# A three-layer graph network: the neighbour sum as two float32r parts instead of one float32 product

## The chip, the cores and the metric

The kernel runs on one core of one Trainium2 chip. The metric is the device time of one execution in microseconds (us). Before the change the median of three runs is 287.69 us (287.55 to 288.91).

## The reference, cut to what matters

The input is `x` (64 graphs, 128 nodes, 128 features) and an adjacency `adj` of zeros and ones (64 x 128 x 128). Three layers share the gate weights:

```
h = relu(layernorm(x))
for i in range(3):
    m    = einsum('bnd,de->bne', h, weight[i])
    aggr = einsum('bst,bsd->btd', adj != 0, m)      # sum over the neighbours
    gi, gh = aggr @ w_ih.T + b_ih, h @ w_hh.T + b_hh
    r = sigmoid(i_r + h_r);  z = sigmoid(i_z + h_z)
    n = tanh(i_n + r * h_n)
    h = (1 - z) * n + z * h
return x + h
```

## The kernel before, in words

**Tiles.** Four graphs make a group (16 groups), so a tile is 128 partitions by 512 columns. The state is held turned: features on the partitions, the nodes of four graphs on the columns. Layer weight and input weight are multiplied into one matrix `v` for each layer at the start, so a step is: sum the rows of the old state over the neighbours (`ps_g`, `aggregate`, L903), and then six gate products, three of the state and three of the sum (`product`, L910 to L912).

**Number format.** Each gate product takes its operands as two float32r parts, a rounded one (`_hi`) and the rest (`_lo`), and adds three products of 128 x 512: hi·hi, hi·lo, lo·hi. ScalarE makes each `_hi` by a copy, VectorE or GpSimd each `_lo` by a subtraction. The neighbour sum alone is in plain float32: four matmuls of 128 x 128 for a step, one for each graph. In the profile such a float32 matmul shows as two records of weight load and two of matmul, so a step has eight of each; a float32r matmul shows as one of each. The rows of the state are the stationary operand, the mask (`mask_all`, ones and zeros) the moving one.

**The rows for the sum.** In layers 1 and 2 TensorE turns the state back into rows (`transpose_state`, L855, into `ps_t`) and ScalarE copies them out (`take_transposed`, L505, tile `nat`, ring of three). In layer 0 the normalised rows (`relu_nat`) are there already. The first three groups (g < TURNED) get the turned state of layer 0 by TensorE, the later ones by a bounce through DRAM.

**Order.** A step is one (layer, group); there are 48, in the list `order`. Every engine walks through slots 0 to 49; in slot `s` the gates of step `s` are made, the end of step `s-1` (update gate, candidate, new state) and preparations for later steps. Slots 11 to 28 are three rounds of a loop of six slots. Every queue is written by hand and is served strictly in that order:

- TensorE in slot `s`: transposes marked "own", the state's candidate product (`ps_hn`), transposes marked "early", the reset products (`ps_r`), the neighbour sum of step `s+1`, transposes marked "late", then the products `ps_in` and `ps_z`.
- VectorE in slot `s`: statistics, mask and squares of groups to come; `difference(s-1)` (L719); `reset_product(s)` (L706), which waits for the gate `r` of step `s`; the place `first_states_lo("early")`; `aggregate_lo` (L697) of step `s+1`; `new_state(s-1)` (L725); `candidate_input(s)` (L712); the place `first_states_lo("late")`.
- ScalarE in slot `s`: update gate of `s-1`; `take_transposed` of the "own" and "early" steps; half of a normalisation (L489); `transferred_hi`; `reset_gate(s)` (L529); `aggregate_hi` (L523); `take_transposed` of the "late" steps; the other half; `state_hi` (L569); candidate (L554).
- GpSimd in slot `s`: `update(s-1)` (L393), `transferred_lo`, the inverse deviation, the residual, `state_lo` (L399).

A transpose is "early" if the sum that needs it stands in the same slot, "late" if it stands in the next. By the functions `transpose_slot` and `aggregate_slot`, the steps of layer 1 and 2 whose transpose is early are 3, 4, 6, 44, 46 and 47, in slots 2, 3, 5, 43, 45 and 46: three while the pipeline fills and three while it empties. The other 26 are late.

Of the kernel before, what the change touches and what calls it, by code (L numbers as in the profile page):

```python
# [6 lines left out]
def gnn_residual_kernel(nc, x, adj, weight, w_ih, w_hh, b_ih, b_hh, out):  # L7
# [13 lines left out]
    ALU = mybir.AluOpType  # L21
    ACT = mybir.ActivationFunctionType

    B, N, D = x.shape
# [33 lines left out]

    STATISTICS, NORMALISE, SQUARES, TAKE = 8, 6, 4, 2
    THIRD = {STATISTICS: 1, NORMALISE: 2, SQUARES: 3, TAKE: 4}

    STORE_SQUARES = 4

# [19 lines left out]
    with ctx:  # L85
# [9 lines left out]


        x_all = sb("x_all", [P, B * D])
        mask_all = sb("mask_all", [P, B * N])
        adj_raw = [sb(f"adj_raw{p}", [P, PER, N], i32) for p in range(2)]
        out_rows = [sb(f"out_rows{p}", [P, COLS]) for p in range(2)]  # L100
        x_squares = [sb(f"x_squares{p}", [P, COLS]) for p in range(2)]
# [19 lines left out]
        var_eps = [sb(f"var_eps{p}", [P, PER]) for p in range(2)]  # L121
        rstd = [sb(f"rstd{p}", [P, PER]) for p in range(2)]
        relu_nat = [sb(f"relu_nat{p}", [P, COLS]) for p in range(2)]
        relu_squares = [sb(f"relu_squares{p}", [P, COLS]) for p in range(2)]

        nat = [sb(f"nat{k}", [P, COLS]) for k in range(RING)]
        g_hi = [sb(f"g_hi{k}", [P, COLS], f32r) for k in range(RING)]
        g_lo = [sb(f"g_lo{k}", [P, COLS], f32r) for k in range(RING)]
        r_sb = [sb(f"r{k}", [P, COLS]) for k in range(RING)]
# [33 lines left out]
        bn_done, stats_done, var_done, rstd_done = sem("bn_done"), sem("stats_done"), sem("var_done"), sem("rstd_done")  # L163
        mean_negated, shift_done = sem("mean_negated"), sem("shift_done")
        centred, relu_done, h0_done = sem("centred"), sem("relu_done"), sem("h0_done")
        mask_done, early_mask_done = sem("mask_done"), sem("early_mask_done")
        relu_squares_made, h_squares_made, squares_ready = sem("relu_squares_made"), sem("h_squares_made"), sem("squares_ready")

        transposed = layer_sems("transposed")
        nat_done = layer_sems("nat_done")  # L170
        h_hi_done, h_lo_done = layer_sems("h_hi_done"), layer_sems("h_lo_done")
        aggregated = layer_sems("aggregated")
        g_hi_done, g_lo_done = layer_sems("g_hi_done"), layer_sems("g_lo_done")
# [199 lines left out]
        def _(pool):  # L373
# [22 lines left out]
            def state_lo(st):  # L396
# [3 lines left out]
                                   h_hi[st.l + 1][st.parity][:, :].bitcast(f32), ALU.subtract) \  # L400
                    .then_inc(h_lo_done[st.l + 1], 1)

            def transferred_lo(st):

                pool.wait_ge(h_hi_done[0], st.g + 1)
                pool.tensor_tensor(h_lo[0][st.parity][:, :], h[0][st.parity][:, :],
                                   h_hi[0][st.parity][:, :].bitcast(f32), ALU.subtract).then_inc(h_lo_done[0], 1)
# [15 lines left out]
            def slot(s, it):  # L423
                if s == 0:
                    inverse_deviation(EARLY[0])
                    inverse_deviation(EARLY[1])
                    mask(EARLY[1])
                    mask(EARLY[2])
                    inverse_deviation(EARLY[2])
                third = s == at[(0, TURNED)] - 1  # L430
                if third:
                    transferred_lo(Step(s + 1, it))
                for st in gates(s - 1, it):
                    if st.n != FINAL.n:
                        update(st)
                for st in first_steps(s, it, TAKE):
                    if not third:
                        transferred_lo(st)
                for st in first_steps(s, it, STATISTICS):
                    inverse_deviation(st)  # L440
                for st in leaving(s, it):
                    residual(st)
                for st in gates(s - 1, it):
                    if st.l < L - 1:
                        state_lo(st)
# [4 lines left out]
        def _(act):  # L450
# [28 lines left out]
            def normalise(st, half):  # L479

                if half == 0:
                    act.wait_ge(shift_done, st.g - 2)
                    act.wait_ge(aggregated[0], st.g - 1)
                    if st.in_loop or st.g0 - 2 >= TURNED:
                        act.wait_ge(relu_squares_made, st.g - 4)
                    else:
                        act.wait_ge(transposed[0], st.g - 1)
                for b in range(half * PER // 2, (half + 1) * PER // 2):
                    ins = act.activation(relu_nat[st.parity][:, b * D:(b + 1) * D],  # L489
                                         x_all[:, bass.ds(st.g * COLS + b * D, D)], ACT.Relu,  # L490
                                         bias=minus_mean[st.parity][:, b:b + 1], scale=rstd[st.parity][:, b:b + 1])
                if half == 1:
                    ins.then_inc(relu_done, 1)

            def take_transposed(st):
                act.wait_ge(transposed[st.l], st.g + 1)
                if st.l == 0:

                    if st.g0 >= 2:
                        act.wait_ge(z_made[0], st.g - 1)  # L500
                    act.copy(h_hi[0][st.parity][:, :], ps_t[:, :]).then_inc(h_hi_done[0], 1)
                else:
                    for last in st.user():
                        act.wait_ge(aggregated[last.l], last.g + 1)
                    act.copy(nat[st.ring][:, :], ps_t[:, :]).then_inc(nat_done[st.l], 1)  # L505

            def first_state(st):

# [62 lines left out]
            def slot(s, it):  # L571
# [20 lines left out]
                    act.wait_ge(bias_ready, 1)  # L592
                for st in first_steps(s, it, NORMALISE):
                    normalise(st, 0)
                for st in first_steps(s, it, TAKE):
                    transferred_hi(st)
                for st in gates(s, it):
# [27 lines left out]
        def _(dve):  # L625
# [62 lines left out]
            def first_state_lo(st):  # L688
                dve.wait_ge(h_hi_done[0], st.g + 1)
                if st.g0 >= 2:  # L690
                    dve.wait_ge(z_made[0], st.g - 1)
                dve.tensor_tensor(h_lo[0][st.parity][:, :], ps_t[:, :], h_hi[0][st.parity][:, :].bitcast(f32),  # L692
                                  ALU.subtract).then_inc(h_lo_done[0], 1)

            def aggregate_lo(st):
                dve.wait_ge(g_hi_done[st.l], st.g + 1)
                dve.tensor_tensor(g_lo[st.ring][:, :], ps_g[:, :], g_hi[st.ring][:, :].bitcast(f32), ALU.subtract) \  # L697
                    .then_inc(g_lo_done[st.l], 1)
# [87 lines left out]
                    .then_inc(weights_lo, 1)  # L786

            def slot(s, it):
                def first_states_lo(when):
                    for st in prepared(s, it, "transpose", when):  # L790
                        if st.l == 0:
                            first_state_lo(st)

                first_states_lo("own")
                if s == 0:
                    aggregate_statistics(EARLY[1])
                    negate_mean(EARLY[1])
# [24 lines left out]
                    reset_product(st)  # L822
                if s == FINAL.n:
                    late_residual(Step(s - 2, it))
                first_states_lo("early")
                if s == 0:
                    aggregate_statistics(EARLY[2])
                    negate_mean(EARLY[2])
# [10 lines left out]
                        candidate_input(st)  # L839
                if s == 0:  # L840
                    scale(EARLY[2])
                first_states_lo("late")
                if s == FINAL.n + 1:
                    final_new_state(FINAL)
                    late_residual(Step(s - 2, it))
# [6 lines left out]
        def _(pe):  # L852
# [36 lines left out]
            def aggregate(st):  # L889

                if st.l == 0:
                    rows = relu_nat[st.parity]
                    pe.wait_ge(relu_done, st.g + 1)
                    wait_for_mask(pe, st.g)
                else:
                    rows = nat[st.ring]
                    pe.wait_ge(nat_done[st.l], st.g + 1)
                last = st.before()
                if last:
                    pe.wait_ge(g_lo_done[last.l], last.g + 1)  # L900
                for b in range(PER):
                    cols = slice(b * P, (b + 1) * P)
                    ins = pe.matmul(ps_g[:, cols], rows[:, cols], mask_all[:, bass.ds(st.g * COLS + b * N, N)],  # L903
                                    start=True, stop=True)
                ins.then_inc(aggregated[st.l], 1)

            def product(ps, w_hi, w_lo, gate, a_hi, a_lo, start, stop, cols=slice(0, COLS)):
# [147 lines left out]
```

## Time and profile before

| | |
|---|---|
| time of the profiled execution | 286.88 us |
| its span, first to last instruction | 285.1 us |
| mean granted TensorE clock | 0.992 of 2.4 GHz |
| TensorE busy | 272.2 us (95%), 1437 matmuls |
| TensorE weight load busy | 227.0 us (80%) |
| VectorE busy | 211.3 us (74%) |
| ScalarE busy | 192.6 us (68%) |
| GpSimd busy | 154.5 us (54%) |
| chain of waits, largest line | `ps_g` L903, 14% of the span |

A row of a time view gives the start in us from the first instruction, the length in us, engine, line, operation, output<-inputs and count; in square brackets the engine's idle time before it and what ended it. PEld is TensorE's weight load, which runs beside the matmul before it. Merged rows (x8) run from the first start to the last end.

### The profile page before, as it was taken

The page shows a single profiled execution, that of the slowest core. Times are in us where ns is not written, and L with a number is a line of the kernel's source. Part 1 is how long each engine was busy: PE and PEld are TensorE (multiplying, and loading weights), DVE is VectorE, ACT ScalarE, POOL GpSimd, SP SyncE. Part 2 cuts the span into 40 slices and gives each one's busy share as a digit, 9 for nine tenths or more (in the row PEclk, how much of TensorE's full clock was granted, in tenths as well). Part 3 has the DMA queues.
Part 4 walks back from the last instruction along what each step waited for, and adds up shares of the span by engine and source line. Part 5 has one row for each costly group of instructions (what it writes and reads, how often), then busy time and mean ns, then how long its engine had stood idle before and what let it go on. Part 6 is the DMA issues. An engine that isn't in the chain of part 4 may idle for free.

```text
span 285.1 us, 5138 instructions
## 1 busy us (share of the span) xinstructions
PE 272.2 (95%) x1437; PEld 227.0 (80%) x1437; DVE 211.3 (74%) x463; ACT 192.6 (68%) x345; POOL 154.5 (54%) x130
## 2 busy tenths in 40 slices
PE   7895998999999999999999999999999999999991
PEld 7683686888888888888888888888888888888880
DVE  3968876695977877886987877788667775665575
ACT  3673885867668686867678686866877747656632
POOL 2533547365274858466464857465745756543530
PEclk9999999999999999999999999999999999999996
DMA  8392051405025163534527163533416064220023
GB/s 214 90 219 79 1 127 57 113 0 140 10 68 121 42 107 110 94 90 96 124 64 156 40 108 113 88 97 84 66 51 98 37 110 80 32 37 2 2 39 109
DMA packets 104740, 23.65 MB, mean 83 GB/s; under 512 B 83984, under 2 KB 103056, under 8 KB 104720
## 3 DMA queue, kind: packets, MB, share of 16 engines
q1 hardware_dynamic: 103920, 23.02, 37.3%
q10 hardware_dynamic: 800, 0.39, 0.5%
q8 instruction: 9, 0.15, 0.2%
q14 instruction: 11, 0.09, 0.1%
HBM read 15.80 MB, written 7.60 MB: 82 GB/s over the span
## 4 chain that ended last, share of the span: by engine, by line
PE 81%; DVE 7%; DMA 3%; issue 3%; ACT 3%; POOL 1%; SPq 1%; DVEq 0%; ACTq 0%; POOLq 0%
PE ps_g L903 14%; PE ps_r L910 7%; PE ps_r L912 7%; PE ps_r L911 7%; PE ps_z L912 7%; PE ps_z L910 7%; PE ps_z L911 7%; PE ps_t L855 5%; PE ps_hn L910 4%; PE ps_in L910 3%; PE ps_hn L912 3%; PE ps_in L911 3%; PE ps_in L912 3%; PE ps_hn L911 3%; DMA x_all<-in_x_dram 1%
## 5 line engine op out<-in xcount | busy, mean ns | idle before, releaser
L393 POOL TENSOR_TENSOR zd<-z,zd 128x512 f32<-128x512 f32 x47 | 60.1, 1279 | 48.4 <-DVE zd L719 48.1
L706 DVE SCALAR_TENSOR_TENSOR rh<-ps_hn,bh,r 128x512 f32<-128x512 f32 x48 | 36.0, 751 | 47.9 <-ACT r L529 43.4
L399 POOL TENSOR_TENSOR h_lo<-h,h_hi 128x512 fp32r<-128x512 f32 x30 | 38.9, 1297 | 44.5 <-ACT h_hi L569 44.5
L554 ACT ACTIVATE ps_n<-rh,bi 128x512 f32<-128x512 f32 x47 | 32.5, 692 | 16.0 <-DVE rh L712 16.0
L569 ACT CAST h_hi<-h 128x512 fp32r<-128x512 f32 x30 | 18.6, 622 | 34.2 <-DVE h L725 34.1
L529 ACT ACTIVATE r<-ps_r,b_rz 128x512 f32<-128x512 f32 x48 | 32.9, 686 | 10.1 <-PE ps_r L912 9.9
L719 DVE TENSOR_TENSOR zd<-h,ps_n 128x512 f32<-128x512 f32 x46 | 31.5, 684 | 10.2 <-ACT ps_n L554 7.7
L903 PEld LDWEIGHTS ps_g<-mask_all,nat 128*128 128x128 f32 x256 | 33.0, 191 | 5.3 <-ACT nat L505 3.1
L903 PE MATMUL ps_g<-mask_all,nat 128*128 128x128 f32 (+1 forms) x256 | 34.2, 276 | 1.0 <-ACT nat L505 1.0
L697 DVE TENSOR_TENSOR g_lo<-ps_g,g_hi 128x512 fp32r<-128x512 f32 x48 | 33.0, 689 | 1.9 <-ACT g_hi L523 1.7
L523 ACT CAST g_hi<-ps_g 128x512 fp32r<-128x512 f32 x48 | 28.1, 585 | 8.2 <-PE ps_g L903 8.2
L712 DVE TENSOR_TENSOR rh<-ps_in,rh 128x512 f32<-128x512 f32 x47 | 32.0, 681 | 0.0
L725 DVE TENSOR_TENSOR h<-ps_n,zd 128x512 f32<-128x512 f32 x45 | 30.7, 682 | 1.4 <-POOL zd L393 1.3
L535 ACT ACTIVATE z<-ps_z,b_rz 128x512 f32<-128x512 f32 x47 | 31.5, 670 | 0.0
L489 ACT ACTIVATE relu_nat<-x_all,minus_mean,rstd 128x128 f32<-128x128 f32 (+1 forms) x52 | 22.8, 491 | 2.4 <-DVE minus_mean L661 1.5
L420 POOL TENSOR_TENSOR x_squares<-h_squares,x_squares 128x512 f32<-128x512 f32 x13 | 16.8, 1296 | 11.7 <-DMA x_squares<-in_x_dram 11.7
L910 PE MATMUL ps_in<-g_hi,v_hi 128*128 128x512 f32 x48 | 22.9, 478 | 0.0
L386 POOL TENSOR_TENSOR rstd<-var_eps,half_power 128x4 f32<-128x4 f32 x16 | 16.5, 1031 | 9.6 <-DVE var_eps L650 9.6
L855 PE MATMUL ps_t<-ident,h 128*128 128x128 f32 x128 | 19.4, 274 | 2.0 <-DVE h L725 2.0
L910 PE MATMUL ps_hn<-h_hi,whh_hi 128*128 128x512 f32 x48 | 19.2, 400 | 1.5 <-DVE h_lo L692 1.5
L910 PE MATMUL ps_r<-h_hi,whh_hi 128*128 128x512 f32 x48 | 19.5, 406 | 0.0
L910 PE MATMUL ps_r<-g_hi,v_hi 128*128 128x512 f32 x48 | 19.0, 396 | 0.0
(117 smaller groups left out, 631.4 us busy)
## 6 DMA issues: line engine op xcount, KB each, us to landing
x_all<-in_x_dram SPq DMA_DIRECT2D x16, 256.0 KB, 3.0
adj_raw<-in_adj_dram SPq DMA_DIRECT2D x16, 256.0 KB, 3.3
x_squares<-in_x_dram SPq DMA_DIRECT2D x52, 64.0 KB, 2.3
bounce<-relu_squares SPq DMA_DIRECT2D x13, 256.0 KB, 2.0
h<-bounce SPq DMA_DIRECT2D x52, 64.0 KB, 2.6
out_dram<-x_squares SPq DMA_DIRECT2D x52, 64.0 KB, 2.0
out_dram<-out_rows SPq DMA_DIRECT2D x2, 256.0 KB, 2.5
out_dram<-relu_nat SPq DMA_DIRECT2D x1, 256.0 KB, 2.6
```

The costliest lines, as they stand in the source:

```text
L393: pool.tensor_tensor(zd[st.ring][:, :], z_sb[st.ring][:, :], zd[st.ring][:, :], ALU.mult) \
L399: pool.tensor_tensor(h_lo[st.l + 1][st.parity][:, :], state(st.l + 1, st)[:, :], h_hi[st.l + 1][st.parity][:, :].bitcast(f32), ALU.subtract) \
L529: act.activation(r_sb[st.ring][:, :], ps_r[:, :], ACT.Sigmoid, bias=b_rz[:, 0:1]).then_inc(r_done[st.l], 1)
L554: act.activation(ps_n[st.n % 2][:, :], rh[st.ring][:, :], ACT.Tanh, bias=bi[:, 2:3]).then_inc(n_done[st.l], 1)
L697: dve.tensor_tensor(g_lo[st.ring][:, :], ps_g[:, :], g_hi[st.ring][:, :].bitcast(f32), ALU.subtract) \
L706: dve.scalar_tensor_tensor(out=rh[st.ring][:, :], in0=ps_hn[:, :], scalar=bh[:, 2:3], in1=r_sb[st.ring][:, :], op0=ALU.add, op1=ALU.mult). ...
L712: dve.tensor_tensor(rh[st.ring][:, :], ps_in[:, :], rh[st.ring][:, :], ALU.add).then_inc(pre_done[st.l], 1)
L855: ins = pe.transpose(dst[:, b * P:(b + 1) * P], src[:, b * P:(b + 1) * P], ident[:, :])
L903: ins = pe.matmul(ps_g[:, cols], rows[:, cols], mask_all[:, bass.ds(st.g * COLS + b * N, N)], start=True, stop=True)
L910: pe.matmul(ps[:, cols], w_hi[:, rows], a_hi[:, cols], start=start, stop=False)
L911: pe.matmul(ps[:, cols], w_hi[:, rows], a_lo[:, cols], start=False, stop=False)
L912: return pe.matmul(ps[:, cols], w_lo[:, rows], a_hi[:, cols], start=False, stop=stop)
```

## The change

The rows that enter the neighbour sum get two float32r parts, and the mask is stored as float32r. For layers 1 and 2 ScalarE's copy out of `ps_t` now rounds (`nat_hi`), and VectorE makes the rest (`natural_lo`) at the places where it made the first states' low parts. For layer 0 from group 3 on, ScalarE makes `relu_hi` and GpSimd `relu_lo`, four slots ahead of the step (group 3: in slot 3). The sum is then eight float32r matmuls for a step, two for each graph. The first three groups of layer 0 keep float32.

```
-    STATISTICS, NORMALISE, SQUARES, TAKE = 8, 6, 4, 2
-    THIRD = {STATISTICS: 1, NORMALISE: 2, SQUARES: 3, TAKE: 4}
+    STATISTICS, NORMALISE, PARTS, SQUARES, TAKE = 8, 6, 4, 4, 2
+    THIRD = {STATISTICS: 1, NORMALISE: 2, PARTS: 3, SQUARES: 3, TAKE: 4}
...
-        mask_all = sb("mask_all", [P, B * N])
+        mask_all = sb("mask_all", [P, B * N], f32r)
...
+            def rows_lo(st):
+
+                pool.wait_ge(relu_hi_done, st.g - TURNED + 1)
+                pool.tensor_tensor(relu_lo[st.parity][:, :], relu_nat[st.parity][:, :],
+                                   relu_hi[st.parity][:, :].bitcast(f32), ALU.subtract).then_inc(relu_lo_done, 1)
...
+            def rows_hi(st):
+
+                act.wait_ge(relu_done, st.g + 1)
+                act.wait_ge(aggregated[0], st.g - 1)
+                act.copy(relu_hi[st.parity][:, :], relu_nat[st.parity][:, :]).then_inc(relu_hi_done, 1)
...
-                    act.copy(nat[st.ring][:, :], ps_t[:, :]).then_inc(nat_done[st.l], 1)
+                    act.copy(nat_hi[st.ring][:, :], ps_t[:, :]).then_inc(nat_hi_done[st.l], 1)
...
+            def natural_lo(st):
+                dve.wait_ge(nat_hi_done[st.l], st.g + 1)
+                dve.tensor_tensor(nat_lo[st.ring][:, :], ps_t[:, :], nat_hi[st.ring][:, :].bitcast(f32), ALU.subtract) \
+                    .then_inc(nat_done[st.l], 1)
...
-                def first_states_lo(when):
+                def turned_lo(when):
                     for st in prepared(s, it, "transpose", when):
                         if st.l == 0:
                             first_state_lo(st)
+                        else:
+                            natural_lo(st)
...
                 for st in gates(s, it):
                     reset_product(st)
...
-                first_states_lo("early")
+                turned_lo("early")
...
-                first_states_lo("late")
+                turned_lo("late")
...
                 if st.l == 0:
-                    rows = relu_nat[st.parity]
-                    pe.wait_ge(relu_done, st.g + 1)
+                    if by_transfer(st.n):
+                        parts, edges = [relu_hi[st.parity], relu_lo[st.parity]], mask_all[:, :]
+                        pe.wait_ge(relu_lo_done, st.g - TURNED + 1)
+                    else:
+                        parts, edges = [relu_nat[st.parity]], mask_all[:, :].bitcast(f32)
+                        pe.wait_ge(relu_done, st.g + 1)
                     wait_for_mask(pe, st.g)
                 else:
-                    rows = nat[st.ring]
+                    parts, edges = [nat_hi[st.ring], nat_lo[st.ring]], mask_all[:, :]
                     pe.wait_ge(nat_done[st.l], st.g + 1)
...
-                    ins = pe.matmul(ps_g[:, cols], rows[:, cols], mask_all[:, bass.ds(st.g * COLS + b * N, N)],
-                                    start=True, stop=True)
+                    for rows in parts:
+                        ins = pe.matmul(ps_g[:, cols], rows[:, cols], edges[:, bass.ds(st.g * COLS + b * N, N)],
+                                        start=rows is parts[0], stop=rows is parts[-1])
```

## Rows read from the trace of the kernel before

**Rows 1.** Busy time by stretches: stretch, length, busy PE, PEld, DVE, ACT, POOL, clock.

```profile
60.00:150.00 90.00, 90.00 (x479) 76.26 (x478) 71.50 (x154) 64.83 (x116) 55.31 (x45) 1.00 0.39 85
```

**Rows 2.** Groups of instructions by line and shape, weight loads of TensorE (busy, mean ns).

```profile
L903 PEld LDWEIGHTS ps_g<-mask_all,nat 128*128 128x128 f32 x256 | 33.0, 191 | 5.3 <-ACT nat L505 3.1
L855 PEld LDWEIGHTS ps_t<-ident,h 128*128 128x128 f32 x128 | 15.0, 141 | 3.7 <-DVE h L725 3.3
...
L910 PEld LDWEIGHTS ps_r<-g_hi,v_hi 128*128 128x128 f32 x48 | 9.0, 188 | 2.5 <-issue 0.4
```

**Rows 3.** Time view of the weight loads in a regular slot, after a neighbour sum.

```profile
156.84 0.19 PEld L910 LDWEIGHTS ps_in<-g_hi,v_hi 128*128 128x128 f32 x1
156.96 0.19 PEld L911 LDWEIGHTS ps_in<-g_lo,v_hi 128*128 128x128 f32 x1
```

**Rows 4.** Time view of TensorE: first and last of twelve 256-wide float32r matmuls.

```profile
276.17 0.28 PE L910 MATMUL ps_z<-h_hi,whh_hi 128*128 128x256 f32 x1
...
277.49 0.28 PE L912 MATMUL ps_g<-g_hi,v_lo 128*128 128x256 f32 x1
```

**Rows 5.** Page, costliest groups: busy, mean ns, idle time before.

```profile
L399 POOL TENSOR_TENSOR h_lo<-h,h_hi 128x512 fp32r<-128x512 f32 x30 | 38.9, 1297 | 44.5 <-ACT h_hi L569 44.5
...
L697 DVE TENSOR_TENSOR g_lo<-ps_g,g_hi 128x512 fp32r<-128x512 f32 x48 | 33.0, 689 | 1.9 <-ACT g_hi L523 1.7
L523 ACT CAST g_hi<-ps_g 128x512 fp32r<-128x512 f32 x48 | 28.1, 585 | 8.2 <-PE ps_g L903 8.2
```

**Rows 6.** Time view of VectorE in a regular slot.

```profile
154.05 0.86 DVE L629 BATCH_NORM_STATS2 stats<-x_all 128x6 f32 x4
...
157.04 0.75 DVE L706 SCALAR_TENSOR_TENSOR rh<-ps_hn,bh,r 128x512 f32<-128x512 f32 x1 [0.49 <-issue]
157.77 0.69 DVE L697 TENSOR_TENSOR g_lo<-ps_g,g_hi 128x512 fp32r<-128x512 f32 x1
```

**Rows 7.** Time view: neighbour sum and reset product in slots 2, 3, 5.

```profile
29.64 0.97 PEld L903 LDWEIGHTS ps_g<-mask_all,nat 128*128 128x128 f32 x8 [0.77 <-ACT nat L505]
...
31.66 0.75 DVE L706 SCALAR_TENSOR_TENSOR rh<-ps_hn,bh,r 128x512 f32<-128x512 f32 x1 [0.97 <-ACT r L529]
...
36.07 0.97 PEld L903 LDWEIGHTS ps_g<-mask_all,nat 128*128 128x128 f32 x8 [0.77 <-ACT nat L505]
...
37.45 0.75 DVE L706 SCALAR_TENSOR_TENSOR rh<-ps_hn,bh,r 128x512 f32<-128x512 f32 x1 [1.80 <-ACT r L529]
...
44.92 0.69 DVE L725 TENSOR_TENSOR h<-ps_n,zd 128x512 f32<-128x512 f32 x1 [0.64 <-POOL zd L393]
...
45.66 0.42 PEld L855 LDWEIGHTS ps_t<-ident,h 128*128 128x128 f32 x4 [0.97 <-DVE h L725]
...
48.07 0.97 PEld L903 LDWEIGHTS ps_g<-mask_all,nat 128*128 128x128 f32 x8 [0.77 <-ACT nat L505]
...
48.69 0.75 DVE L706 SCALAR_TENSOR_TENSOR rh<-ps_hn,bh,r 128x512 f32<-128x512 f32 x1 [1.04 <-ACT r L529]
```

**Rows 8.** Time view: the same in slots 43, 45, 46.

```profile
253.06 0.97 PEld L903 LDWEIGHTS ps_g<-mask_all,nat 128*128 128x128 f32 x8 [0.21 <-ACT nat L505]
...
254.11 0.75 DVE L706 SCALAR_TENSOR_TENSOR rh<-ps_hn,bh,r 128x512 f32<-128x512 f32 x1 [1.46 <-ACT r L529]
...
264.15 0.97 PEld L903 LDWEIGHTS ps_g<-mask_all,nat 128*128 128x128 f32 x8 [0.19 <-ACT nat L505]
...
265.21 0.75 DVE L706 SCALAR_TENSOR_TENSOR rh<-ps_hn,bh,r 128x512 f32<-128x512 f32 x1 [1.48 <-ACT r L529]
...
269.84 0.97 PEld L903 LDWEIGHTS ps_g<-mask_all,nat 128*128 128x128 f32 x8 [0.34 <-ACT nat L505]
...
270.76 0.75 DVE L706 SCALAR_TENSOR_TENSOR rh<-ps_hn,bh,r 128x512 f32<-128x512 f32 x1 [1.33 <-ACT r L529]
```

**Rows 9.** Busy time by stretches at the end; the eighth figure is the granted clock.

```profile
278.50:279.00 0.50, 0.00 (x0) 0.00 (x0) 0.50 (x2) 0.50 (x2) 0.00 (x0) 1.00 0.65 188
...
281.00:281.50 0.50, 0.48 (x2) 0.08 (x1) 0.50 (x2) 0.00 (x0) 0.00 (x0) 0.50 0.00 0
```

More of the change, by code:

```diff
@@ L123, in gnn_residual_kernel @@
         relu_nat = [sb(f"relu_nat{p}", [P, COLS]) for p in range(2)]
+        relu_hi = [sb(f"relu_hi{p}", [P, COLS], f32r) for p in range(2)]
+        relu_lo = [sb(f"relu_lo{p}", [P, COLS], f32r) for p in range(2)]
         relu_squares = [sb(f"relu_squares{p}", [P, COLS]) for p in range(2)]
-        nat = [sb(f"nat{k}", [P, COLS]) for k in range(RING)]
+        nat_hi = [sb(f"nat_hi{k}", [P, COLS], f32r) for k in range(RING)]
+        nat_lo = [sb(f"nat_lo{k}", [P, COLS], f32r) for k in range(RING)]
         g_hi = [sb(f"g_hi{k}", [P, COLS], f32r) for k in range(RING)]
@@ L165, in gnn_residual_kernel @@
         centred, relu_done, h0_done = sem("centred"), sem("relu_done"), sem("h0_done")
+        relu_hi_done, relu_lo_done = sem("relu_hi_done"), sem("relu_lo_done")
         mask_done, early_mask_done = sem("mask_done"), sem("early_mask_done")
@@ L169, in gnn_residual_kernel @@
         transposed = layer_sems("transposed")
-        nat_done = layer_sems("nat_done")
+        nat_hi_done, nat_done = layer_sems("nat_hi_done"), layer_sems("nat_done")
         h_hi_done, h_lo_done = layer_sems("h_hi_done"), layer_sems("h_lo_done")
@@ L438, in slot @@
                         transferred_lo(st)
+                for st in first_steps(s, it, PARTS):
+                    rows_lo(st)
                 for st in first_steps(s, it, STATISTICS):
@@ L482, in normalise @@
                     act.wait_ge(shift_done, st.g - 2)
-                    act.wait_ge(aggregated[0], st.g - 1)
                     if st.in_loop or st.g0 - 2 >= TURNED:
                         act.wait_ge(relu_squares_made, st.g - 4)
+                        act.wait_ge(relu_lo_done, st.g - 4)
                     else:
+                        act.wait_ge(aggregated[0], st.g - 1)
                         act.wait_ge(transposed[0], st.g - 1)
@@ L493, in normalise @@
                     ins.then_inc(relu_done, 1)
+            def rows_hi(st):
+                act.wait_ge(relu_done, st.g + 1)
+                act.wait_ge(aggregated[0], st.g - 1)
+                act.copy(relu_hi[st.parity][:, :], relu_nat[st.parity][:, :]).then_inc(relu_hi_done, 1)
             def take_transposed(st):
@@ L594, in slot @@
                     normalise(st, 0)
+                for st in first_steps(s, it, PARTS):
+                    rows_hi(st)
                 for st in first_steps(s, it, TAKE):
@@ L792, in first_states_lo @@
                             first_state_lo(st)
-                first_states_lo("own")
+                        else:
+                            natural_lo(st)
+                turned_lo("own")
                 if s == 0:
```

## The prediction, made before the changed kernel ran

> **What bounds the kernel now.** Read first the busy time by stretches: between 60 and 150 us TensorE is busy for all 90.00 of 90.00 us at granted clock 1.00, VectorE for 71.50, ScalarE for 64.83, GpSimd for 55.31 [rows 1]. So in the steady part whatever TensorE's stream needs is the time, and up to 18 us of 90 are free on VectorE, more on the others. Then read the weight loads by shape and the distance from one to the next, because a change of number format acts there [rows 2 to 4]. Last, read the time view of the slots in which the pipeline fills and empties: there TensorE waits for others in small amounts, and an added dependence shows at once [rows 7, 8].
>
> **What the format does to TensorE.** A step's sum is eight records before (four float32 matmuls, two passes each) and eight after (four graphs, two parts). From the first of eight loads to the end of the last is 0.97 us, one load lasts 0.19, so they follow at (0.97 - 0.19) / 7 = 0.111 us [rows 7]. The matmul behind a float32r load will stream 128 columns in one pass; the twelve 256-wide ones follow at (277.49 - 276.17) / 11 = 0.120 us [rows 4], so for 128 columns the columns alone are some 0.06. But the load has to be in first. In a regular slot the first float32r load after the sum starts at 156.84, and the next, which can start only when the array has taken the first, at 156.96 [rows 3]: 0.12 us for a 128 x 128 float32r load. By record length float32r loads (188 ns) are like float32 (191 ns) and unlike the transposes' (141 ns) [rows 2]. So the pair follows at 0.11 to 0.12, not 0.06: the new sum is bound by its weight loads and takes what the old one took. Against 0.111 the upper end is 0.009 x 8 = 0.07 us a step; 45 steps are changed (32 of layers 1 and 2, 13 of layer 0), so 0 to +3.3 us, and -1 us if the last matmul of each sum, 0.05 shorter, lets the next product in sooner on half the steps. I take +1.5 us.
>
> A rule that bears on it: the Trainium skill (TensorE: Matmul & The Clock Gate, LDWEIGHTS) puts a load at its column count over 1.2 GHz, 107 ns for 128 columns; by that the sum stays the same, and the trace agrees (0.12 us). The same page (Weight-path perf modes) says that the fast weight load is on for 128 weights in a type that isn't FP32. If float32r fell under it here, the load would stop binding; that is the second rival below.
>
> **What it adds elsewhere in regular slots.** VectorE gets a subtraction of 0.69 us in two of three slots, GpSimd one of 1.30 in one of three, ScalarE a copy of 0.59 in one of three [rows 5]; the copy out of `ps_t` stays a copy. Take three regular slots, some 16 us: VectorE gets 1.4 us and had 16 x 18.5 / 90 = 3.3 free, GpSimd 1.3 with 6.2 free, ScalarE 0.6 with 4.5 free [rows 1]. Placement: the late `natural_lo` goes between `candidate_input` and the statistics that start at 154.05. It is done by 154.75, and the sum that needs it begins seven loads ahead of 156.84, at 156.06 [rows 3, 6]: 1.3 us of cover. Everything behind it on VectorE (statistics, mask, the difference, then the reset product) starts up to 0.69 later, and the reset product had 0.49 idle before it [rows 6], so it slips 0.2. Nine products of 512 columns (0.21 us each at least, twice the 0.107 of 256 columns) stand between the load at 156.84 and the next use of its bank, so that use isn't before 158.7, and the reset product ends at 157.8 [rows 3, 6]: 0.9 us of slack, and TensorE doesn't feel 0.2. Cost 0; without that cover it would be 0.2 us in one of three slots, 13 of them, under 3 us. `relu_hi` and `relu_lo` are made four slots ahead and three slots before use. The later statistics delay SyncE's loads by the same 0.7 us, for groups needed several slots later: 0. The number of DMAs is unchanged.
>
> **The six early slots.** Here is the cost. In slots 2, 3, 5, 43, 45 and 46 transpose, copy, low part and sum all lie in one slot. Before, the sum of step s+1 waited only for ScalarE's copy, which ScalarE makes ahead of the gate `r` of step s. Now it waits for `natural_lo`, which stands in VectorE's queue at "early", behind `reset_product(s)`; that waits for `r`, which waits for TensorE's reset products, the ones directly ahead of the sum. So TensorE ends them and then stands idle through sigmoid, reset product and low part. Behind `natural_lo` on VectorE are `aggregate_lo`, `new_state` and `candidate_input`; the first would wait for the sum anyway, and TensorE's next transposes wait for the state, so all of it slips together and nothing overtakes.
>
> Price of one: the reset product's start, plus 0.73 until the next VectorE instruction starts (157.04 to 157.77) [rows 6], plus 0.74 from the start of a VectorE result to TensorE's first load of it (44.92 to 45.66) [rows 7], minus the start of the sum's first load as it is.
> - Slot 2: 31.66 + 1.47 - 29.64 = 3.49 [rows 7].
> - Slot 3: 37.45 + 1.47 - 36.07 = 2.85, plus 0.50 because `rows_hi` of group 3 now stands ahead of `r` on ScalarE (0.59 long [rows 5], some 0.1 of it overlapped): 3.35.
> - Slot 5: 48.69 + 1.47 - 48.07 = 2.09, plus 0.50 for group 4: 2.59.
> - Slot 43: 254.11 + 1.47 - 253.06 = 2.52; slot 45: 265.21 + 1.47 - 264.15 = 2.53; slot 46: 270.76 + 1.47 - 269.84 = 2.39 [rows 8].
> Sum 16.9 us. Some comes back: TensorE already waited 0.5 to 1.0 us for a state at 45.66 [rows 7], which shrinks when the other engines have caught up, and in slots 2 and 3 `r` was late because ScalarE was behind, so the second stall finds it about 1 us less behind. I take 1.6 off: 15.3 us (13.5 to 17).
>
> **The clock.** After a stretch from 278.5 in which TensorE ran nothing, still at 1.00, the stretch from 281.0 shows 0.50 [rows 9]. The six stalls leave it idle for 2.4 to 4 us each (the price of each with the idle time that was there). No row shows how much a fall in mid-kernel costs. Bound from below: 0, if the products around the gaps keep it up. Bound from above: each fall makes the following stretch run at half speed until it rises; a slot's work is about 5.4 us (16 / 3), and if a third to a half of it ran at half speed, the loss is some 1.8 us, six times 11 us. I take half of that less a little, +5.
>
> **Sum.** 286.9 (profiled execution: span 285.1 and 1.8 around it) + 1.5 + 0 + 15.3 + 5 = 308.7. The median of the three runs is 0.8 above the profiled execution, so for the runs I say 309.
>
> **Rivals.**
> 1. Narrow float32r isn't fast at all: a 128-column float32r matmul is carried out like a float32 one, in two passes. For: no row has one narrower than 256, and 256 is where load and columns are of equal length (0.12). Against: 256-wide runs at one pass, and so does every float32r load. Then a step's sum is 16 records, 8 x 0.111 = 0.89 us more, 45 times 40 us: 309 + 39 = 348, slower still.
> 2. The other side: the weight load doesn't bind a 128-wide stream. A load would cost what the transposes' does, pairs would follow at about 0.067 (0.120 less the 0.053 of 128 columns), and the sum takes 0.044 x 8 = 0.35 us less, 45 times 15.9. For: the record lengths are modelled, and only 0.12 in rows 3 speaks for the load as such. Against: just that 0.12, and 188 ns against 141 [rows 2]. The stalls stay. Without clock falls the time is 287.7 + 15.3 - 15.9 = 287, no change; with 5 us for the clock 292, slower. It decides for not slower only if pairs follow under 0.069 and the clock holds.
> 3. The stalls are as said, and the clock doesn't fall: 287.7 + 1.5 + 15.3 = 304.5. For: the granted clock was 1.00 throughout [rows 1] though the filling slots had waits of 0.3 to 1 us. This is inside my range.
> 4. The early low part is covered (VectorE reaches it before TensorE needs it), so that only the format counts: 289. Against: the order of VectorE's queue, which waits for `r` first. I see no way round it.
>
> **How the numbers follow.** Forecast (load-bound sum, six stalls, clock partly lost, case 3 included): 0.84. Rival 1: 0.07. Rival 2: 0.06, a third of it within the bound of no change. Rival 4: 0.03, mostly within. The range 300 to 317 is the forecast's own: stalls 13.5 to 17, format -1 to 3.3, clock 0 to 11, not all at one end; it holds about 0.8. A difference of 0.5% (1.4 us) is what a measurement of this kernel can tell. Slower by more: 0.84 + 0.07 + 0.04 + 0.01 = 0.96; within: 0.03; faster: 0.01.
>
> **What would show it.** Eight records for a step's sum with loads at 0.11 to 0.12: the format term (16 records: rival 1; 0.07: rival 2). TensorE idle 2.4 to 4 us before `ps_g` in six places, put down to VectorE's `nat_lo`, right behind `rh`: the stalls. Regular slots of TensorE without idle time and of the same length: the cover. A granted clock under 1.00 in the 4 us behind those six places: the clock term. I am wrong if the steady stretch of the trace gets longer by more than 0.1 us a slot, or if `nat_lo` in slots 43 to 46 starts before `rh`.

## The result, and the profile after

The changed kernel takes 312.67 us (median of 4 runs, 311.68 to 314.64), the kernel before 287.62 (287.33 to 288.91): ratio 1.087, 95% interval 1.081 to 1.093. It is 25 us slower; 309 was predicted, with a range of 300 to 317. The profiled execution is the longest of the four (314.64 us). A run over 1.5% above the fastest of its kernel is left out of every median here; there is one, in "Rows behind the gate" (293.80 with it, 293.22 without).

The page of the changed kernel, engine busy times and the granted clock in 40 slices:

```profile
span 312.8 us, 5215 instructions
PE 285.0 (91%) x1437; PEld 232.6 (74%) x1437; DVE 232.6 (74%) x495; ACT 196.7 (63%) x358; POOL 171.2 (55%) x143
...
PEclk9999588789999999999999999999999999979979
```

TensorE has the same 1437 matmul records as before, so the narrow float32r matmuls don't run as two passes each. The clock, 9 in all slices but the last before, has two soft places: slices 5 to 9, where the pipeline fills, and 36 and 39, where it empties.

The weight loads of the sum in the changed kernel, by shape:

```profile
L936 PEld LDWEIGHTS ps_g<-mask_all,nat_lo 128*128 128x128 f32 x128 | 25.8, 201 | 0.4
L936 PEld LDWEIGHTS ps_g<-mask_all,nat_hi 128*128 128x128 f32 x128 | 25.6, 200 | 24.7 <-DVE nat_lo L718 21.7 <-issue 2.6
```

Against the line of before in [rows 2] there are again 256 loads, of 200 ns instead of 191 (the mean holds some at the lower clock), but the idle time ahead of them is 24.7 us instead of 5.3, and 21.7 of it is ended by VectorE's `nat_lo`. In the view of waits (total us, times, longest) the matmuls say the same:

```profile
PE ps_g L936 <- DVE nat_lo L718: 16.1, 7, 3.8
```

Seven waits: the six early slots take 15.9 us of the 16.1.

One of the six early slots (43) in the changed kernel, time view, answering to the rows of slot 43 in [rows 8]:

```profile
270.58 0.39 PE L945 MATMUL ps_r<-g_hi,v_lo 128*128 128x512 f32 x1
271.01 0.69 ACT L548 ACTIVATE r<-ps_r,b_rz 128x512 f32<-128x512 f32 x1 [0.37 <-PE ps_r L945]
271.79 0.75 DVE L732 SCALAR_TENSOR_TENSOR rh<-ps_hn,bh,r 128x512 f32<-128x512 f32 x1 [1.51 <-ACT r L548]
272.45 0.68 DVE L718 TENSOR_TENSOR nat_lo<-ps_t,nat_hi 128x512 fp32r<-128x512 f32 x1
273.19 0.19 PEld L936 LDWEIGHTS ps_g<-mask_all,nat_hi 128*128 128x128 f32 x1 [2.65 <-DVE nat_lo L718]
273.19 0.33 PE L936 MATMUL ps_g<-mask_all,nat_hi 128*128 128x128 f32 x1 [2.22 <-DVE nat_lo L718]
```

This is the chain of the prediction, link by link: last reset product, sigmoid, reset product, low part, sum. From the start of one sum to the start of the next the slot took 5.69 us before and takes 8.13 now.

**Where the 27.7 us of span went.** The starts of the first weight load of each of the 48 sums, from both traces (differences of unrounded times):

| stretch | before | changed | difference |
|---|---|---|---|
| start to the sum of step 7 | 53.5 | 67.6 | +14.1 |
| step 7 to step 43 (36 slots) | 193.9 | 197.5 | +3.6 |
| step 43 to step 47 | 22.5 | 31.2 | +8.7 |
| step 47 to the end | 15.2 | 16.6 | +1.3 |

The loss in the middle row isn't even: the 25 slots from 12 to 36 lose 3.8 us together, 0.15 us each, and the other eleven lose nothing.

The clock behind three of the stalls, busy times by stretches (busy PE, PEld, DVE, ACT, POOL, then the clock):

```profile
59.30:62.70 3.40, 3.40 (x14) 3.27 (x15) 0.81 (x2) 1.14 (x2) 0.00 (x0) 0.50 0.70 146
...
273.20:276.70 3.50, 3.50 (x16) 3.21 (x17) 1.29 (x2) 1.17 (x2) 0.00 (x0) 0.59 0.00 0
288.30:296.30 8.00, 5.78 (x31) 4.58 (x31) 4.54 (x7) 3.57 (x6) 3.79 (x3) 1.00 0.01 2
```

From 59.3, where slot 5's stall ends, TensorE works without a gap at half rate; from 273.2, behind the first late stall, mostly so (0.59). The third line begins behind the stall of slot 45, which is as long, and runs at 1.00 throughout, through the stall of slot 46 as well; from 297.7 to 301.1 the clock is then low again (0.51). So of six stalls five have a slow stretch behind them, and the same idle time doesn't always bring the clock down.

### The profile page after: what moved, and what is told of

It is laid out like the page before. It is cut to its first block, busy times and chain, and to the rows that moved or that the text cites. A ratio compares the mean times of both kernels' runs of the same rounds, so it can differ in the third digit from the quotient of the medians.

```text
span 312.8 us, 5215 instructions
## 1 busy us (share of the span) xinstructions
PE 285.0 (91%) x1437; PEld 232.6 (74%) x1437; DVE 232.6 (74%) x495; ACT 196.7 (63%) x358; POOL 171.2 (55%) x143
## 4 chain that ended last, share of the span: by engine, by line
PE 40%; DVE 25%; issue 14%; ACT 11%; POOL 6%; DVEq 1%; DMA 1%; ACTq 1%; POOLq 0%
PE ps_g L936 7%; DVE rh L738 5%; DVE rh L732 5%; ACT r L548 5%; POOL zd L397 4%; PE ps_z L943 4%; PE ps_z L944 4%; PE ps_z L945 3%; PE ps_r L943 3%; PE ps_r L944 3%; PE ps_r L945 3%; DVE nat_lo L718 3%; PE ps_t L883 3%; DVE zd L745 3%; DVE h L751 2%
## 5 line engine op out<-in xcount | busy, mean ns | idle before, releaser
L732 DVE SCALAR_TENSOR_TENSOR rh<-ps_hn,bh,r 128x512 f32<-128x512 f32 x48 | 36.0, 750 | 43.8 <-ACT r L548 33.5
L936 PE MATMUL ps_g<-mask_all,nat_hi 128*128 128x128 f32 (+1 forms) x128 | 32.4, 289 | 16.2 <-DVE nat_lo L718 16.1
L936 PEld LDWEIGHTS ps_g<-mask_all,nat_hi 128*128 128x128 f32 x128 | 25.6, 200 | 24.7 <-DVE nat_lo L718 21.7
L723 DVE TENSOR_TENSOR g_lo<-ps_g,g_hi 128x512 fp32r<-128x512 f32 x48 | 32.9, 685 | 14.2 <-ACT g_hi L542 14.1
L936 PE MATMUL ps_g<-mask_all,nat_lo 128*128 128x128 f32 (+1 forms) x128 | 31.9, 285 | 0.0
L936 PEld LDWEIGHTS ps_g<-mask_all,nat_lo 128*128 128x128 f32 x128 | 25.8, 201 | 0.4
L718 DVE TENSOR_TENSOR nat_lo<-ps_t,nat_hi 128x512 fp32r<-128x512 f32 x32 | 21.8, 681 | 0.0
L883 PE MATMUL ps_t<-ident,h 128*128 128x128 f32 x128 | 20.4, 283 | 1.4 <-DVE h L751 1.4
```

The lines of the kernel that those rows point to most:

```text
L732: dve.scalar_tensor_tensor(out=rh[st.ring][:, :], in0=ps_hn[:, :], scalar=bh[:, 2:3], in1=r_sb[st.ring][:, :], op0=ALU.add, op1=ALU.mult). ...
L936: ins = pe.matmul(ps_g[:, cols], rows[:, cols], edges[:, bass.ds(st.g * COLS + b * N, N)], start=rows is parts[0], stop=rows is parts[-1])
```

## The experiments

Each kernel ran beside the kernel before on the same chip, and its ratio is against those runs. "Middle" is the stretch from the sum of step 7 to that of step 43, 193.9 us before.

### The early low parts ahead of the reset product

```
+                if s > 1:
+                    turned_lo("early")
                 for st in gates(s, it):
                     reset_product(st)
                 if s == FINAL.n:
                     late_residual(Step(s - 2, it))
-                turned_lo("early")
+                if s <= 1:
+                    turned_lo("early")
```

> The changed kernel with one move: in the six early slots VectorE makes the low part of the turned state ahead of the reset product instead of behind it. Theory A (the wait behind the gate r makes the stalls, and the stalls make the clock fall): of the 22.8 us that the first seven slots and the last five added, some 18 go; what stays is the subtraction itself in the path, about 0.7 us in six slots, and the 3.6 us that the 36 slots between lost: 295 us (292 to 299). Rival B (VectorE's added load or the new format makes the edges slow, wherever the subtraction stands): above 305.

Measured 296.35 us, ratio 1.026 (1.022 to 1.029): 16.3 us of the 25 come back from moving one instruction ahead of another in six slots. TensorE's waits in this kernel:

```profile
PE ps_g L939 <- DVE nat_lo L718: 4.2, 7, 1.1
```

against 16.1 us before the move. The slots of steps 43, 45 and 46 take 6.36, 6.36 and 6.42 us: 0.67 to 0.73 over the kernel before, which is the subtraction itself. The middle is still 197.6. Theory A holds, B falls.

### The rounded part twice

```
-                    parts, edges = [nat_hi[st.ring], nat_lo[st.ring]], mask_all[:, :]
+                    parts, edges = [nat_hi[st.ring], nat_hi[st.ring]], mask_all[:, :]
...
-                        else:
-                            natural_lo(st)
...
-                for st in first_steps(s, it, PARTS):
-                    rows_lo(st)
```

> The changed kernel without any low part of the rows: the rounded part goes through the sum twice, so TensorE does the same eight float32r matmuls, but neither VectorE's nor GpSimd's subtraction is there, nor the wait for it (the output is another one: twice the rounded sum). Theory A (eight float32r loads take what eight float32 loads took): 288 us (286.5 to 290). Rival C (a narrow float32r matmul is itself dearer than a float32 pass): over 291, with loads of ps_g further apart than 0.12 us. Rival D (it is cheaper): under 284.

Measured 287.10 us, ratio 0.996 (0.994 to 0.998), middle 193.2. Its loads:

```profile
L932 PEld LDWEIGHTS ps_g<-mask_all,nat_hi 128*128 128x128 f32 x256 | 33.5, 192 | 3.6 <-ACT nat_hi L522 1.0
```

256 loads of 192 ns, 33.5 us busy, against 256 of 191 ns and 33.0 us before [rows 2]. The format alone is worth 0.4% here; theory A holds, C and D both fall.

### One part

Against the kernel just above:

```
-                    parts, edges = [nat_hi[st.ring], nat_hi[st.ring]], mask_all[:, :]
+                    parts, edges = [nat_hi[st.ring]], mask_all[:, :]
```

> As the run with the rounded part twice, but with one matmul for each graph: four float32r matmuls in a sum instead of eight (the low part of the rows is left out of the computation). If the number of weight loads sets the time of the sum, each of 45 sums gets 4 x 0.11 = 0.44 us shorter: 288 - 20 = 268 us (265 to 272). If another engine becomes the bound on the way, TensorE shows waits in the regular slots and the time stays above 274.

Measured 280.39 us, ratio 0.974 (0.970 to 0.977). Half the loads do make the sums shorter, but only 7 us of the expected 20 arrive. Where they stop:

```profile
PE ps_hn L939 <- DVE rh L730: 4.3, 11, 1.1
```

TensorE, done earlier, now waits before the next step's `ps_hn` until VectorE has read that bank in the reset product. These 4.3 us are only a part: the weight loads of `ps_hn` stand idle for another 17.6 us in all, which the view puts down to "issue". The time view shows that it is the same wait:

```profile
149.92 0.75 DVE L730 SCALAR_TENSOR_TENSOR rh<-ps_hn,bh,r 128x512 f32<-128x512 f32 x1 [1.32 <-ACT r L546]
...
150.79 0.19 PEld L939 LDWEIGHTS ps_hn<-h_hi,whh_hi 128*128 128x128 f32 x1 [0.42 <-issue]
150.82 0.48 PE L939 MATMUL ps_hn<-h_hi,whh_hi 128*128 128x512 f32 x1
```

The matmul starts 0.15 us after the reset product ends, and in the 25 slots from 12 to 36 it is never more than 0.21; in the kernel before it is 0.75 to 1.71 in all of them but one. The middle is 188.3, 5.6 less than before, where 36 slots at 0.44 would give 16. So the estimate that TensorE's stream is the time [rows 1] holds only downwards to about 5.2 us a slot; below that the chain reset products, sigmoid, reset product is next.

### Filling the stalls

```
+                if st.l and transpose_slot(st.n) == aggregate_slot(st.n):
+                    for _ in range(8):
+                        pe.matmul(ps_g[:, 0:P], ident[:, :], ident[:, :], start=True, stop=True)
                 if st.l:
                     parts, edges = [nat_hi[st.ring], nat_lo[st.ring]], mask_all[:, :]
                     pe.wait_ge(nat_done[st.l], st.g + 1)
```

> The changed kernel, with eight 128 x 128 float32 matmuls of the identity put into ps_g in each of the six early slots, ahead of the wait for the low part (ps_g is overwritten by the sum). They run inside the stalls and keep TensorE busy. Theory A: the stalls stay, the clock holds at 1.00, and what the falls cost goes, about 6 us in the first slots and 2 to 3 in the last: 304 us (302 to 307). Rival E (the excess in the first slots isn't the clock but longer waits): 311 to 314, or the granted clock falls all the same.

Measured 306.34 us, ratio 1.062 (1.060 to 1.064): 6.3 us below the changed kernel, with 48 more float32 matmuls than it (96 records). Two stretches of it, with the stalls of slots 43 and 46, in the columns of [rows 1]:

```profile
265.00:273.00 8.00, 7.57 (x48) 6.56 (x47) 4.52 (x7) 3.35 (x6) 1.28 (x1) 1.00 0.06 11
...
281.00:289.00 8.00, 7.58 (x46) 6.53 (x46) 4.53 (x8) 3.57 (x6) 3.51 (x3) 1.00 0.00 0
```

The clock is at 1.00 in both, and the slots of steps 43, 45 and 46 take 8.13, 8.14 and 8.01 us: the stalls are all there, only the slow stretches behind them are gone. The first 62 us have one slow stretch left (26.8 to 30.2 us, at 0.50), which begins ahead of the first stall. From step 43 to 47 it needs 29.7 us against 31.2, up to step 7 62.1 against 67.6. Theory A holds, E falls; the clock's part is 6.3 us in the medians.

### Everything but the format

```
-        mask_all = sb("mask_all", [P, B * N], f32r)
-        nat_hi = [sb(f"nat_hi{k}", [P, COLS], f32r) for k in range(RING)]
+        mask_all = sb("mask_all", [P, B * N])
+        nat_hi = [sb(f"nat_hi{k}", [P, COLS]) for k in range(RING)]
...
-                    parts, edges = [nat_hi[st.ring], nat_lo[st.ring]], mask_all[:, :]
+                    parts, edges = [nat_hi[st.ring]], mask_all[:, :]
```

> The changed kernel with every new instruction, wait and place, but the copies are plain float32 and the sum takes them in float32, four matmuls for a step (the low parts are made and waited for, not summed). Theory A (the whole loss is waits and the clock, the format nothing): as the changed kernel, 312.7 us (311 to 315). If the format had a part in it, this run is more than 2 us away from it, on either side.

Measured 308.43 us, ratio 1.072 (1.067 to 1.077), 4.2 us below the changed kernel, so by its own terms theory A missed. But the stretches say where: the middle is 197.5, as in the changed kernel, step 43 to 47 takes 29.7, as with the filled stalls, and the first stretch 64.1 instead of 67.6. The difference lies in the slow stretches alone. This kernel from 260 to 300 us, with all three late stalls:

```profile
260.00:300.00 40.00, 33.03 (x178) 26.97 (x176) 24.00 (x39) 18.95 (x32) 15.29 (x12) 1.00 0.10 19
```

It has the same stalls and keeps the clock at 1.00. That isn't chance of one execution: the mean granted clock of its four runs is 0.969 to 0.978, that of the changed kernel's four 0.959 to 0.965. Whether float32 passes hold the clock up better than float32r ones, or the stalls only fell otherwise in time, these runs don't tell. In the regular slots, where the clock is at 1.00 in both, the format makes no difference: 197.5 and 197.5.

### Rows behind the gate

```
-                for st in first_steps(s, it, PARTS):
-                    rows_hi(st)
                 for st in first_steps(s, it, TAKE):
                     transferred_hi(st)
                 for st in gates(s, it):
                     reset_gate(st)
+                for st in first_steps(s, it, PARTS):
+                    rows_hi(st)
```

> The kernel with the early low parts ahead, and besides ScalarE's rounded copy of the normalised rows behind the gate r instead of ahead of it. Its middle (sum of step 7 to sum of step 43) took 197.6 us against 193.9 before. Theory F (the copy ahead of r makes r, and with it VectorE's chain, late): most of the 3.7 us goes, 296.4 to 293 us. Theory G (VectorE's own added work fills its queue in two of three slots): under 1 us goes, 295.5 to 296.5.

(On top of the early low parts ahead.) Measured 293.22 us, ratio 1.017 (1.011 to 1.023); middle 195.7 instead of 197.6. Half of the middle's loss was ScalarE's copy ahead of `r`, the other half stays: neither F nor G alone.

### Layer 0 as before

```
-                    if by_transfer(st.n):
-                        parts, edges = [relu_hi[st.parity], relu_lo[st.parity]], mask_all[:, :]
-                        pe.wait_ge(relu_lo_done, st.g - TURNED + 1)
-                    else:
-                        parts, edges = [relu_nat[st.parity]], mask_all[:, :].bitcast(f32)
-                        pe.wait_ge(relu_done, st.g + 1)
+                    parts, edges = [relu_nat[st.parity]], mask_all[:, :].bitcast(f32)
+                    pe.wait_ge(relu_done, st.g + 1)
```

(and no `rows_hi`, no `rows_lo`; early low parts ahead.)

> The kernel with the early low parts ahead, and layer 0 as before the change (float32, no rounded rows, nothing added on ScalarE and GpSimd); only layers 1 and 2 have two parts. Theory F (work added on ScalarE and GpSimd for layer 0): the middle returns to 194 us, in all 292.5. Theory G (VectorE's 0.69 us in two of three slots): the middle keeps 2 us or more of its 3.7, in all 294 to 296.

Measured 293.23 us, ratio 1.019 (1.013 to 1.024), middle 195.5. Taking the copy away does what moving it behind the gate does; GpSimd's `relu_lo` costs nothing that shows. The remaining 1.6 us of the middle are left for VectorE, which the next run tries.

### The small instruction first

```
+                if s >= 7:
+                    for st in first_steps(s + 1, it, NORMALISE):
+                        shift(st)
                 turned_lo("late")
```

(and no more in its own slot from slot 8 on; on top of the rows behind the gate.)

> The run with the rows behind the gate, and VectorE's small minus_mean instruction moved ahead of the late low part, into the slot before. In the changed kernel it stands behind the low part, falls beside GpSimd's h_lo and lasts 0.66 us on average instead of 0.15. If that is GpSimd holding the memory port they share, it is back at 0.15 to 0.2 and some 0.5 us goes in each of the slots in which VectorE binds, at most 12: 293.8 down to 290 to 292. If the length has another reason, it stays at 0.6 and so does the time.

Measured 291.88 us, ratio 1.013 (1.008 to 1.017), middle 193.8, as before the change. The group of this instruction in the kernel before, then in the changed one:

```profile
L661 DVE SCALAR_TENSOR_TENSOR minus_mean<-mean_var,rstd 128x4 f32<-128x4 f32 x13 | 2.0, 154 | 0.0
```

```profile
L682 DVE SCALAR_TENSOR_TENSOR minus_mean<-mean_var,rstd 128x4 f32<-128x4 f32 x13 | 8.6, 662 | 0.0
```

And in the time view of the changed kernel:

```profile
166.00 1.28 POOL L403 TENSOR_TENSOR h_lo<-h,h_hi 128x512 fp32r<-128x512 f32 x1 [0.61 <-ACT h_hi L588]
166.38 0.92 DVE L682 SCALAR_TENSOR_TENSOR minus_mean<-mean_var,rstd 128x4 f32<-128x4 f32 x1
```

Four columns of work take 154 ns before and 662 after, on average. The last two lines show why: VectorE's instruction ends at 167.30, GpSimd's at 167.28; it had to wait it out. So it is in nine of the 13 groups, eight of them with 0.92 to 0.94 us; in the other four nothing of GpSimd runs beside it and it lasts 0.15. Moved ahead it lasts 0.15 us in twelve, and 0.94 in the one that still falls beside `h_lo` (213 ns on average). With this and the two moves above, the regular slots are free of loss, and what stays of the change lies at the edges (57.1 and 24.5 us against 53.5 and 22.5 in the table).

### Bfloat16

Both kernels of this section make rows and mask in bfloat16 (the mask of the first three groups in float32 too, for layer 0):

```
-        mask_all = sb("mask_all", [P, B * N], f32r)
-        nat_hi = [sb(f"nat_hi{k}", [P, COLS], f32r) for k in range(RING)]
+        mask_all = sb("mask_all", [P, B * N], bf16)
+        mask_early = sb("mask_early", [P, 3 * COLS])
+        nat_hi = [sb(f"nat_hi{k}", [P, COLS], bf16) for k in range(RING)]
```

> As the run with the rounded part twice, but rows and mask in bfloat16 for the sums of layers 1 and 2 and for layer 0 from group 3 on: the same eight matmuls of 128 x 128, with weights of two bytes (the low part is left out of the computation, the rounded one counts twice). If it is the load of a four-byte weight that sets the time of the pair, the loads come closer than 0.11 us, down to the 0.055 us of 128 columns, a sum is up to 0.45 us shorter, and the time goes from 287.1 to about 280, where the run with one part stood. If a pair takes 0.11 us for another reason, the time stays at 287.

Measured 280.38 us, ratio 0.974 (0.969 to 0.978). One sum of it, weight loads in the time view, and their group:

```profile
163.45 0.45 PEld L935 LDWEIGHTS ps_g<-mask_all,nat_hi 128*128 128x128 bf16 x8 [0.28 <-issue]
```

```profile
L935 PEld LDWEIGHTS ps_g<-mask_all,nat_hi 128*128 128x128 bf16 x256 | 14.4, 98 | 10.3 <-issue 9.0 <-ACT nat_hi L528 1.3
```

Eight loads in 0.45 us, less 0.1 for the last, over seven: 0.05 us apart, half of the 0.111 with four-byte weights [rows 7]. Together with the 0.12 us of a float32r load ahead of a wide product [rows 3] this says that the pair is bound by its load. Rows and mask both became narrow, so the run alone doesn't tell the weight's width from the mask's; the load records (98 instead of 192 ns) speak for the weight's.

> The run with the rows behind the gate, but both parts of the rows and the mask in bfloat16 (layer 0's first three groups in float32 as before). Eight loads follow at 0.055 instead of 0.11 us, 45 x 0.44 = 20 us less of TensorE's stream against 293.8. If VectorE's queue binds the regular slots, as the waits for the low part say, only part of it comes out: 283 to 288 us, with TensorE waiting for the low part in most slots. If TensorE were the bound, 274.

Two real bfloat16 parts, early low parts ahead, rows behind the gate: 287.78 us, ratio 1.000 (0.997 to 1.002). Against 293.22 with float32r parts 5.4 us of 20 arrive; TensorE's matmuls wait for the low part and the bank (`ps_g` for `nat_lo` 3.7 us, `ps_hn` for `rh` 4.6 us). The first expectation holds. Two parts even at half the load time do no more than pay for their subtraction.

### One part where it costs nothing

```
-                    parts, edges = [nat_hi[st.ring], nat_lo[st.ring]], mask_all[:, :]
+                    parts, edges = [nat_hi[st.ring]], mask_all[:, :]
```

(layers 1 and 2; layer 0 as before the change, so no instruction is added.)

> The sum with one rounded float32r part in layers 1 and 2 alone, layer 0 in float32 as before the change; no instruction is added anywhere, and the copy out of the transpose bank does the rounding (the low part of the rows is left out of the computation). 32 sums get 0.44 us shorter: 14 us if nothing else binds, 274 us. The run with one part in all layers gave 8 us where 20 were counted, with TensorE waiting for the reset product before the state's candidate product. If that wait came from the copy ahead of r, this run gets 11 to 14 us (274 to 277); if VectorE's and ScalarE's chain binds by itself, about 8 (280).

Measured 277.89 us, ratio 0.965 (0.961 to 0.969), the fastest of all, with a middle of 185.5. It drops the low part, so the sum carries the rounding of one float32r operand. Of 14 us 10 arrive, which lies between the two cases of the expectation; TensorE's wait for `rh` is 2.4 us.

> The run with one rounded float32r part in all layers, with ScalarE's rounded copy of the normalised rows behind the gate r instead of ahead of it (the low part of the rows is left out of the computation). There TensorE waited 4.3 us for the reset product, 2.4 us in the run that leaves layer 0 alone. If the copy's place is what lost it, the middle (sum of step 7 to sum of step 43) falls from 188.3 to under 185.5 and the time from 280.4 to 275 to 277, below the 277.9 of the run that leaves layer 0 alone. If ScalarE's added 0.6 us counts wherever it stands, 278 to 280.

One part in all layers with the copy behind the gate: 278.34 us, ratio 0.966 (0.963 to 0.969), middle 186.5, 5.2 us of waits for `rh`. The second case. Moving the copy gives 2 us back, but 13 more sums are shorter than in the run before and nothing comes of it. That ScalarE's added copy eats it is the likely reason; no run shows it apart.

## Why the prediction was right, and where it was not

**The format** (+1.5, bounds -1 to +3.3). Right in kind: a float32r pair of 128 columns is bound by its load and takes what a float32 pass takes. In size it is between 0 (the middle of "Everything but the format", 197.5 as in the changed kernel) and -1.2 us (ratio 0.996 with the rounded part twice), so +1.5 was too much and the lower bound of -1 about right. Rivals 1 and 2 fall: eight records for a sum, and loads at 0.11 us.

**The six stalls** (15.3, bounds 13.5 to 17). The three late ones were put at 2.52, 2.53 and 2.39; with the clock held they are 8.13, 8.14 and 8.01 us long against 5.69: 2.44, 2.45, 2.32. The first, slot 2, was put at 3.49 and came out at 3.42 (9.59 to 13.01). Slots 3 and 5 were put at 3.35 and 2.59 and came out, with filled stalls, at 2.39 (6.43 to 8.82) and 2.82 (7.03 to 9.85); the prediction had taken about 1 us back for the second stall. The first stretch with filled stalls is 8.6 us longer than before, the three late stalls make 7.2: 15.8 in all. Moving the low part ahead of the reset product gave 16.3 us back, a part of which is clock, less the 0.7 us that each move leaves in the path. Right, with its mechanism, and rival 4 falls: `nat_lo` starts behind `rh` in slot 43, as forecast. The stalls leave TensorE idle for 2.2 to 3.8 us.

**The clock** (+5, bounds 0 to 11). Right in kind, 6.3 us in the medians, and not at every stall. The +5 was half of an upper bound and no row fixed it, so that it came this near is in part luck. Rival 3 (no fall) is what filling the stalls made: 306.3, where 304.5 was worked out for it.

**The regular slots** (0, with a bound "under 3 us"). This step failed. The changed kernel loses 3.6 us between steps 7 and 43, over the bound given. By the prediction's own sign of being wrong, more than 0.1 us a slot, it stands on the line over 36 slots and is past it in slots 12 to 36, with 0.15. The prediction let the reset product slip 0.2 us in one slot of three, on 0.49 us of idle time and 0.9 us of slack, by adding 0.69 us to VectorE's queue. Three things were left out of that sum: ScalarE's `rows_hi` stands ahead of `r` in regular slots too (it was counted only in slots 3 and 5), and takes 1.9 us of the 3.6; `minus_mean`, shifted by 0.69 us, falls beside GpSimd's `h_lo` and grows by 0.4 to 0.8 us in nine slots, 1.9 us in the end; and when all are late the 1.3 us of cover and the 0.9 us of slack are gone. The reset product, which ended 0.75 us or more ahead of the next `ps_hn` in 24 of the 25 slots from 12 to 36, now ends 0.08 to 0.48 ahead in 24 of them, and the low part itself is late for the sum. The changed kernel between 60 and 265 us:

```profile
DVE rh L732 <- ACT r L548: 17.8, 15, 1.8
...
PEld ps_g L936 <- DVE nat_lo L718: 3.2, 11, 0.4
```

The first line was 30.4 us, 25 times, between 60 and 247 us of the kernel before: now the reset product finds VectorE idle less often, as the engine itself is behind. The second line is a wait that the middle did not have before.

The sum of the parts, 15.8 + 3.6 + 6.3 of clock, is 25.7, against 25 measured; the format lies inside the first two, which are read from traces with the new format. The prediction's own sum is 308.7 and 0.8 for the runs, which makes 309.5, not 309; its distance from 312.67 is about what the regular slots lose, with the format put 1.5 us too high and the clock 1.3 too low.

A page states the mechanism of the second item: the Trainium skill (SBUF — State Buffer, two separate sides) says that a VectorE instruction with two SBUF inputs and a GpSimd instruction that reads SBUF share a port pair, which the one that starts first holds for its whole length. By that rule `minus_mean` (two SBUF inputs), which starts 0.38 us behind `h_lo`, waits and `nat_lo` (one from PSUM) doesn't; the trace agrees, 662 ns against 154 for the one, 681 for the other beside GpSimd (25 times) or not (7 times).

## What to carry to other kernels

Splitting a narrow matmul's stationary operand in two float32r parts saves nothing at 128 columns, because as many weight loads as before go through at 0.11 us each; look at the distance of the loads before you count columns. A new wait is priced by what stands ahead of its producer in that engine's queue, not by its own length: here 0.7 us of work became 2.4 us because it stood behind an instruction that waits for the very engine it serves, and moving it one place gave 16 us back. Behind a stall of TensorE of 2 to 4 us there can be a slow stretch: give it a term of its own. And when a queue is shifted by half a microsecond, look at what its small instructions fall beside.

## What the runs showed of the hardware that I had not expected

- Bfloat16 weight loads of 128 x 128 follow at 0.05 us, four-byte ones at 0.11 (records of 98 and 192 ns).
- A VectorE instruction of 128 x 4 took 0.92 us beside a GpSimd subtraction and ended 0.02 us after it.
- A stall that leaves TensorE idle for about 2.2 us (the record of `ps_g` in slot 43) brought the granted clock to 0.50 behind slots 43 and 46 of the changed kernel, not behind slot 45, and behind none of the late slots of another kernel with equal stalls. What decides is left open.
